# The last expert job's second layer in fp16 parts instead of fp32

## The chip, the cores and the metric

The kernel runs on the 8 cores of one Trainium2 chip. The batch of 16 is split over the cores, 2 sequences on each; the cores do not talk to each other. The metric is the device time in microseconds of the slowest core. Each core has TensorE (matrix multiplication), VectorE, ScalarE, GpSimd and SyncE (which here issues DMAs), each with its own stream of instructions; they meet at semaphores.

## The reference, cut to what matters

A block of cross attention and then a mixture of experts, each added to x through a tanh gate. The change is in the second part. It is computed for all eight experts and all tokens, and the two best experts of each token are then taken with weights (here as a sum over all eight in which the others have weight zero).

```python
x = x + tanh(g_xattn[0]) * attention(layernorm(x), ctx_1024, ...)     # 16 x 256 tokens, 1601 context rows
xt = layernorm(x)
probs = softmax(xt @ gate_w.T)                                        # 8 experts, the top 2 are taken
h = gelu(einsum('td,ndh->tnh', xt, w1) + b1)                          # 128 -> 512
out_all = einsum('tnh,nhd->tnd', h, w2) + b2                          # 512 -> 128
x = x + tanh(g_ffn[0]) * (selected out_all * top_w).sum()
```

## The kernel before, in words

The attention takes the first 350 us or so and is not touched. After it come 16 expert jobs on each core, NJOBS = 16: job n is sequence n // 8 (256 tokens, as two halves of 128) with expert n % 8.

A job has these steps, each one a function that is named here with its line:

- **up(n)**, TensorE, L944: the first layer. Four chunks of 128 hidden units, each with three fp16 products (L777 to L779: high x high, low x high, high x low), 12 matmuls with 256 columns.
- **gelu(n)**, ScalarE, L676: bias and gelu of the four chunks into an fp32 buffer `hid`, one of four (HBUF).
- **down(n)**, TensorE, L961 and L971: the second layer in fp32, 2 halves of the tokens x 4 chunks, 8 matmuls with 128 columns. The profile shows each as two passes.
- or, for jobs in SPLIT_JOBS, **hidden_parts(n)**, VectorE, L1345 on: a cast of the whole hidden tensor (128x1024) to fp16 (`hid_h`, L1352) and a subtraction that leaves the low part (`hid_l`, L1354), into one of three buffers (SPLIT); and then **down_split(n)**, TensorE, L975: 24 fp16 matmuls with 128 columns (L987 to L989).
- **accumulate(n)**, VectorE, L1370: two instructions, one for each half of the tokens, which multiply the result by the tokens' weight for this expert and add it to X. For jobs in SPLIT_JOBS the weight comes from `wscaled` (divided by the scale SW of the fp16 weights), else from `wsel`.

The results of odd and even jobs go to two banks of PSUM, pa1 and pa0. `take` (called at L965 and L977) makes TensorE wait until accumulate(n-2) has read the bank. The order on each engine is written out by hand. TensorE issues up(n+2), then the second layer of job n. VectorE, in turn n of its loop, does hidden_parts(n+2) where n+2 is in SPLIT_JOBS, then accumulate(n), then small work: after n=6 and n=12 the addition of the expert biases to X (add_biases, L1338), and some steps of the gate. accumulate(7) and accumulate(13) wait for that addition. The fp16 parts of the second layer's weights are made on ScalarE (down_high, L744) and VectorE (down_low, L1343) in the turns 0 to 5, for all eight experts.

At the end SyncE waits for the last accumulate and sends X out (L433).

Of the kernel before, what the change touches and what calls it, by code (L numbers as in the profile page):

```python
# [41 lines left out]
NE, HID = 8, 512  # L42
# [3 lines left out]
NJOBS = B * NE  # L46
# [45 lines left out]
W_AFTER = {4: (0, 1), 6: (2,), 7: (3,)}  # L92
W2_AFTER = 5
W_STEPS = {(6, 3): 0, (6, 8): 1, (7, 1): 2, (7, 4): 3, (7, 8): 4, (7, 10): 5}
SPLIT_JOBS = range(NE, NJOBS - 1)
W2_JOBS = {0: (0,), 1: (1,), 2: (2, 3), 3: (4,), 4: (5, 6), 5: (7,)}
W_JOBS = {1: 6, 2: 7}

# [27 lines left out]
def flamingo_block(nc, x, ctxT, mask, g_x, g_f, wq, wk, wv, wo2, bias_f, bias_far, gateT, w1, b1T, w2, b2,  # L126
# [8 lines left out]
    with ctx:  # L135
# [404 lines left out]
        def _(act):  # L540
# [126 lines left out]
            def gelu(n):  # L667
                e = n % NE
                if n - HBUF in SPLIT_JOBS:
                    act.wait_ge(s["hid_lo"], n - HBUF - NE + 1)  # L670
# [95 lines left out]
        def _(pe):  # L766
# [134 lines left out]
            def out_proj(u):  # L901
                take("mp", s["y_up"], u + 1)
                pe.wait_ge(s["on_up"], u + 1)
                if u == 0:
                    pe.wait_ge(s["const_in"], 16 * N_CONST)
                for q in range(QT):
                    for hh in range(2):
                        last = pe.matmul(mp[:, q * 128:(q + 1) * 128],  # L908
                                         onorm[:, hh * M + q * 128:hh * M + (q + 1) * 128],
                                         wo_sb[:, u % HKV * 2 + hh, :], start=(hh == 0), stop=(hh == 1))  # L910
                last.then_inc(s["wo_ps"], 1)
# [63 lines left out]
            def down_split(n):  # L975
                e, bk = n % NE, f"pa{n % 2}"
                take(bk, s["acc_up"], QT * (n + 1))  # L977
                pe.wait_ge(s["w2_hi"], e + 1)
                pe.wait_ge(s["w2_lo"], e + 1)
                pe.wait_ge(s["hid_hi"], n - NE + 1)  # L980
                pe.wait_ge(s["hid_lo"], n - NE + 1)
                hh, hl = hid_h[n % SPLIT], hid_l[n % SPLIT]
                for j in range(QT):
                    o = bank[bk][:, j * 128:(j + 1) * 128]
                    for c in range(HC):
                        t, w = slice(c * M + j * 128, c * M + (j + 1) * 128), slice((e * HC + c) * 128, (e * HC + c + 1) * 128)
                        pe.matmul(o, hh[:, t], W2h[:, w], start=(c == 0), stop=False)  # L987
                        pe.matmul(o, hl[:, t], W2h[:, w], start=False, stop=False)
                        last = pe.matmul(o, hh[:, t], W2l[:, w], start=False, stop=(c == HC - 1))  # L989
                last.then_inc(s["down_ps"], 1)  # L990
# [97 lines left out]
            for n in range(NJOBS):  # L1088
                if n + 2 < NJOBS:
                    up(n + 2)  # L1090
                if n == 1:
                    out_proj(UNITS - 1)
                if n in SPLIT_JOBS:
                    down_split(n)
# [18 lines left out]
        def _(dve):  # L1113
# [231 lines left out]
            def hidden_parts(n):  # L1345

                if n == NE:
                    dve.wait_ge(s["pv_ps"], KT * UNITS)
                if n >= NE + SPLIT:
                    dve.wait_ge(s["down_ps"], n - SPLIT + 1)  # L1350
                dve.wait_ge(s["gelu_up"], HC * (n + 1))
                dve.tensor_copy(hid_h[n % SPLIT], hid[n % HBUF]).then_inc(s["hid_hi"], 1)  # L1352
                dve.wait_ge(s["hid_hi"], n - NE + 1)
                dve.tensor_tensor(hid_l[n % SPLIT], hid[n % HBUF], hid_h[n % SPLIT], ALU.subtract).then_inc(s["hid_lo"], 1)  # L1354

            def accumulate(n):
# [8 lines left out]
                for j in range(QT):  # L1365
                    i = b * QT + j
                    if n:
                        dve.wait_ge(s["acc_up"], QT * (n - 1) + j + 1)
                    weight = wscaled[:, j, e:e + 1] if n in SPLIT_JOBS else wsel[:, i, e:e + 1]
                    dve.scalar_tensor_tensor(X[:, i, :], bank[f"pa{n % 2}"][:, j * 128:(j + 1) * 128],  # L1370
# [95 lines left out]
            for n in range(NJOBS):  # L1466
                if n + 2 in SPLIT_JOBS:
                    hidden_parts(n + 2)
# [81 lines left out]
```

## Time and profile before

| | |
|---|---|
| time, median of 3 runs | 400.68 us (400.61 to 401.26) |
| the profiled execution's own time | 402.79 us |
| its span, slowest core | 401.0 us (cores 397.1 to 401.0) |
| busy, TensorE matmul | 372.9 us (93%) |
| busy, TensorE weight load | 179.1 us (45%) |
| busy, VectorE | 298.8 us (75%) |
| busy, ScalarE | 199.4 us (50%) |
| busy, GpSimd | 282.8 us (71%) |

The span goes from the first to the last instruction of a core. PE is TensorE's matmul, PEld its weight load, DVE VectorE, ACT ScalarE, POOL GpSimd, SP SyncE. The ends of matmuls are modelled, so one matmul's time overlaps the next one's; what counts for a sequence of them is the distance between their starts. All rows are from the slowest core, core 0, and its times count from the start of its span.

### The profile page before, as it was taken

What the parts mean: (1) busy time and instruction counts of PE and PEld (TensorE: products, weight loads), DVE (VectorE), ACT (ScalarE), POOL (GpSimd) and SP (SyncE); (2) the same over time, 40 slices, a digit from 0 to 9 for tenths busy, and PEclk for the clock granted to TensorE, in tenths of its full rate; (3) what the DMA queues carried; (4) which work ended last, traced back from release to release, by engine and by line L of the source; (5) the groups of instructions that cost most, each with busy time, mean ns of one, the idle gap of its engine ahead of it and who ended that gap; (6) DMA issues with size and microseconds to landing.
All of it is one profiled execution on the core that took longest, in us unless ns stands there. A gap on an engine that the chain in (4) does not pass through costs nothing.

```text
span 401.0 us, 6212 instructions; the slowest of 8 cores (397.1 to 401.0 us)
## 1 busy us (share of the span) xinstructions
PE 372.9 (93%) x2150; PEld 179.1 (45%) x2150; DVE 298.8 (75%) x723; ACT 199.4 (50%) x282; POOL 282.8 (71%) x142
## 2 busy tenths in 40 slices
PE   0489879999999999999999999999999999979997
PEld 0376643433344334444442333324233323579986
DVE  6798888869685969386959695873977426885895
ACT  4263334355433543365326444533574586979552
POOL 9066248987999898859787987999699889620000
PEclk9999999999999999999999999999999999999999
DMA  6766640704400370304004606310500101000000
GB/s 130 262 196 157 201 138 0 220 31 113 157 1 2 82 199 0 80 2 157 2 1 85 197 0 185 120 38 23 188 0 2 53 0 55 1 2 2 0 15 16
DMA packets 13527, 31.19 MB, mean 78 GB/s; under 512 B 2052, under 2 KB 3342, under 8 KB 13496
## 3 DMA queue, kind: packets, MB, share of 16 engines
q1 hardware_dynamic: 13496, 30.80, 26.9%
q8 instruction: 17, 0.28, 0.3%
q14 instruction: 14, 0.11, 0.1%
HBM read 22.72 MB, written 0.33 MB: 57 GB/s over the span
## 4 chain that ended last, share of the span: by engine, by line
PE 79%; DVE 15%; issue 3%; DMA 1%; ACT 1%; DVEq 0%; SPq 0%; ACTq 0%
PE op L881 25%; PE pa L827 12%; PE st L856 11%; PE st L861 10%; PE mp L777 3%; DVE pm L1179 2%; PE pa L971 2%; PE mp L897 2%; DVE junk L1176 2%; PE mp L779 2%; PE mp L778 2%; DVE st L1201 2%; PE mp L908 2%; PE st L777 1%; DVE arena L1144 1%
## 5 line engine op out<-in xcount | busy, mean ns | idle before, releaser
L477 POOL TENSOR_TENSOR esum<-esum,E 128x1024 f32<-128x1024 f32 (+1 forms) x83 | 197.5, 2379 | 18.4 <-ACT E L605 10.7
L605 ACT ACTIVATE E<-st 128x1024 f32<-128x1024 f32 (+1 forms) x104 | 106.2, 1023 | 144.1 <-PE st L861 71.0
L881 PE MATMUL op<-E,V 128*64 128x512 f32 (+1 forms) x416 | 110.5, 614 | 0.0
L827 PE MATMUL pa<-K,Q 65*128 65x320 f16 x224 | 74.3, 337 | 0.9 <-issue 0.4
L856 PE MATMUL st<-Q,K 66*128 66x512 f16 (+1 forms) x208 | 73.2, 381 | 1.9 <-DMA Q<-mT 1.2
L1176 DVE CUSTOM_DVE_ANT_0 junk<-pa,WB 128x320 f32<-128x320 f32 x112 | 50.8, 488 | 27.2 <-PE pa L827 25.6
L1179 DVE TENSOR_REDUCE pm<-pa 128x1 f32<-128x481 f32 x112 | 68.4, 650 | 3.3 <-PE pa L827 1.2
L861 PE MATMUL st<-Q,K 128*128 128x512 f16 (+1 forms) x208 | 67.2, 379 | 0.0
L1201 DVE SCALAR_TENSOR_TENSOR st<-WB,anyb,st 128x512 f32<-128x512 f32 (+1 forms) x48 | 48.0, 1016 | 17.5 <-PE st L856 15.1
L827 PEld LDWEIGHTS pa<-K,Q 65*128 65x128 f16 x224 | 21.7, 97 | 62.2 <-DVE pm L1176 33.0
L881 PEld LDWEIGHTS op<-E,V 128*64 128x64 f32 (+1 forms) x416 | 21.7, 135 | 34.8 <-issue 31.4
L472 POOL TENSOR_TENSOR esum<-E 128x1024 f32<-128x1024 f32 x8 | 18.9, 2360 | 18.0 <-ACT E L605 18.0
L856 PEld LDWEIGHTS st<-Q,K 66*128 66x128 f16 (+1 forms) x208 | 19.5, 99 | 25.0 <-ACT E L605 9.8
L676 ACT ACTIVATE arena<-st,b_sb 128x256 f32<-128x256 f32 x64 | 25.1, 477 | 11.0 <-PE st L779 10.9
L861 PEld LDWEIGHTS st<-Q,K 128*128 128x128 f16 (+1 forms) x208 | 20.0, 99 | 21.7 <-issue 4.9
L460 POOL TENSOR_TENSOR arena<-arena 128x256 f32<-128x256 f32 (+1 forms) x14 | 9.8, 727 | 13.0 <-DVE arena L1144 13.0
L971 PE MATMUL pa<-arena 128*128 128x128 f32 x144 | 17.6, 275 | 0.0
L777 PE MATMUL st<-xnT,arena 128*128 128x256 f16 x64 | 17.5, 273 | 0.0
L778 PE MATMUL st<-xnT,arena 128*128 128x256 f16 x64 | 17.4, 273 | 0.0
L779 PE MATMUL st<-xnT,arena 128*128 128x256 f16 x64 | 17.4, 273 | 0.0
L777 PE MATMUL pa<-arena 128*128 128x256 f16 (+1 forms) x14 | 4.1, 300 | 13.9 <-DVE arena L1122 13.1
L484 POOL TENSOR_TENSOR arena<-arena 128x1024 f16<-128x1024 f32 (+1 forms) x8 | 13.8, 1730 | 4.4 <-ACT arena L566 4.4
(182 smaller groups left out, 561.2 us busy)
## 6 DMA issues: line engine op xcount, KB each, us to landing
WB<-bias_rel SPq DMA_DIRECT2D x8, 1536.0 KB, 7.7
K<-arena SPq DMA_DIRECT2D x23, 200.1 KB, 3.6
Q<-arena SPq DMA_DIRECT2D x23, 128.0 KB, 2.3
stage<-in_w SPq DMA_DIRECT2D x4, 512.0 KB, 3.7
arena<-in_w SPq DMA_DIRECT2D x4, 512.0 KB, 6.9
arena<-in_ctxT SPq DMA_DIRECT2D x2, 512.0 KB, 5.4
arena<-in_rope_k SPq DMA_DIRECT2D x2, 512.0 KB, 13.1
stage<-in_wq SPq DMA_DIRECT2D x2, 512.0 KB, 10.6
```

Source lines behind the costliest of these rows:

```text
L477: pool.tensor_tensor(acc[0:r], acc[0:r], E[0:r, n % ERING, :], ALU.add).then_inc(s["sum_up"], 1)
L605: act.activation(E[0:r, n % ERING, :], stp[n % 2][0:r, :], ACT.Exp).then_inc(s["e_up"], 1)
L777: pe.matmul(o, ah, bh, start=True, stop=False)
L778: pe.matmul(o, al, bh, start=False, stop=False)
L827: pe.matmul(bank[bk][:, 0:n], Q1[0:MROW + 1, g, hq * 128:(hq + 1) * 128], K1[0:MROW + 1, g, k0:k0 + n], start=True, stop=True).then_inc(s[ ...
L856: last = pe.matmul(o, K1[0:XROW + 1, g, k], Q1[0:XROW + 1, g, cols], start=first, stop=not first)
L861: last = pe.matmul(o, K2[:, g, k], Q2[:, g, cols], start=first, stop=not first)
L881: last = pe.matmul(op[hf * D:hf * D + D, :], V[0:r, b, t, g * D:(g + 1) * D], E[0:r, n % ERING, hf * 512:hf * 512 + 512], start=(t == 0), ...
L971: last = pe.matmul(bank[bk][:, j * 128:(j + 1) * 128], hid[n % HBUF][:, t], W2[:, w], start=(c == 0), stop=(c == HC - 1))
L1176: dve.tensor_tensor_reduce(junk[:, i % 2, 0:n], src, WB[v % 2][:, j, a:a + n], 1.0, -3.0e38, ALU.add, ALU.max, pm[:, hq, c:c + 1]).then_in ...
L1179: dve.tensor_reduce(pm[:, hq, c:c + 1], src, AX.X, ALU.max).then_inc(s["pa_max"], 1)
L1201: dve.scalar_tensor_tensor(p3, WB[u % 2][:, j0:j0 + nj, t * 128:t * 128 + w], anyb[:, b:b + 1], p3, ALU.mult, ALU.add).then_inc(s["bias_do ...
```

## The change

SPLIT_JOBS held the jobs 8 to 14. It now holds 8 to 15: the last job too runs hidden_parts(15), down_split(15) and an accumulate with `wscaled`.

```diff
@@ -92,7 +92,7 @@
 W_AFTER = {4: (0, 1), 6: (2,), 7: (3,)}
 W2_AFTER = 5
 W_STEPS = {(6, 3): 0, (6, 8): 1, (7, 1): 2, (7, 4): 3, (7, 8): 4, (7, 10): 5}
-SPLIT_JOBS = range(NE, NJOBS - 1)
+SPLIT_JOBS = range(NE, NJOBS)
 W2_JOBS = {0: (0,), 1: (1,), 2: (2, 3), 3: (4,), 4: (5, 6), 5: (7,)}
 W_JOBS = {1: 6, 2: 7}
```

The places that read it:

```python
# VectorE, L1345 on
def hidden_parts(n):
    if n == NE:
        dve.wait_ge(s["pv_ps"], KT * UNITS)
    if n >= NE + SPLIT:
        dve.wait_ge(s["down_ps"], n - SPLIT + 1)
    dve.wait_ge(s["gelu_up"], HC * (n + 1))
    dve.tensor_copy(hid_h[n % SPLIT], hid[n % HBUF]).then_inc(s["hid_hi"], 1)
    dve.wait_ge(s["hid_hi"], n - NE + 1)
    dve.tensor_tensor(hid_l[n % SPLIT], hid[n % HBUF], hid_h[n % SPLIT], ALU.subtract).then_inc(s["hid_lo"], 1)
...
for n in range(NJOBS):
    if n + 2 in SPLIT_JOBS:
        hidden_parts(n + 2)
    accumulate(n)
...
# TensorE
    if n in SPLIT_JOBS:
        down_split(n)
    else:
        down(n)
```

## Rows read from the trace of the kernel before

**Rows 1.** Spans and granted clock by core: the slowest and the fastest.
```profile
core 0: 401.0 us, clock 1.000
core 7: 397.1 us, clock 1.000
```

**Rows 2.** The chain of waits, its end: start us, us, what.
```profile
396.23 1.85 PE pa L971 x16
398.11 0.35 DVE X L1370
398.46 0.26 DVEq L135
```

**Rows 3.** Timeline of TensorE near the end: start us, us, engine line, operation, out<-in.
```profile
394.73 0.22 PE L987 MATMUL pa<-E,V 128*128 128x128 f16 x1
...
396.01 0.22 PE L989 MATMUL pa<-E,V 128*128 128x128 f16 x1
396.07 2.00 PE L971 MATMUL pa<-arena 128*128 128x128 f32 x16
```

**Rows 4.** Timeline of VectorE, from 376 us on.
```profile
376.62 0.42 DVE L1338 TENSOR_TENSOR X<-mp,X 128x256 f32<-128x256 f32 x1
376.96 0.17 DVE L1293 TENSOR_SCALAR ga<-wsel 128x16 f32<-128x16 f32 x1
...
384.02 0.60 DVE L1370 SCALAR_TENSOR_TENSOR X<-pa,wscaled,X 128x128 f32<-128x128 f32 x2
...
392.02 0.69 DVE L1352 CAST V<-arena 128x1024 f16<-128x1024 f32 x1
392.75 1.23 DVE L1354 TENSOR_TENSOR V<-arena,V 128x1024 f16<-128x1024 f32 x1
393.89 0.60 DVE L1370 SCALAR_TENSOR_TENSOR X<-pa,wscaled,X 128x128 f32<-128x128 f32 x2
394.60 0.42 DVE L1338 TENSOR_TENSOR X<-mp,X 128x256 f32<-128x256 f32 x1
395.11 0.61 DVE L1370 SCALAR_TENSOR_TENSOR X<-pa,wscaled,X 128x128 f32<-128x128 f32 x2
396.27 0.61 DVE L1370 SCALAR_TENSOR_TENSOR X<-pa,wscaled,X 128x128 f32<-128x128 f32 x2 [0.55 <-PE pa L989]
398.11 0.61 DVE L1370 SCALAR_TENSOR_TENSOR X<-pa,wsel,X 128x128 f32<-128x128 f32 x2 [1.23 <-PE pa L971]
```

**Rows 5.** Timeline of ScalarE, its last group.
```profile
392.99 1.57 ACT L676 ACTIVATE arena<-st,b_sb 128x256 f32<-128x256 f32 x4 [1.08 <-PE st L779]
```

**Rows 6.** Timeline of all engines around down_split(10), 384 to 386 us.
```profile
384.29 0.34 DVE L1370 SCALAR_TENSOR_TENSOR X<-pa,wscaled,X 128x128 f32<-128x128 f32 x1
...
384.68 0.10 PEld L987 LDWEIGHTS pa<-E,V 128*128 128x128 f16 x1 [0.35 <-DVE X L1370]
384.68 0.23 PE L987 MATMUL pa<-E,V 128*128 128x128 f16 x1
...
385.98 0.22 PE L989 MATMUL pa<-E,V 128*128 128x128 f16 x1
```

**Rows 7.** Timeline of TensorE around its pause before 357.5 us.
```profile
357.50 0.38 PE L932 MATMUL mp<-ident,wsel 128*8 128x128 f32 x2 [1.54 <-DVE X L1223]
357.71 0.27 PE L777 MATMUL st<-xnT,arena 128*128 128x256 f16 x1
357.82 0.27 PE L778 MATMUL st<-xnT,arena 128*128 128x256 f16 x1
```

**Rows 8.** Busy time after that pause: us, engines (instructions), PEclk, DMA share, GB/s.
```profile
357.50:358.90 1.40, 1.40 (x13) 1.25 (x14) 1.36 (x8) 0.44 (x3) 0.00 (x0) 1.00 0.05 12
```

**Rows 9.** Lines 744 and 1343, the parts of the second layer's weights.
```profile
L744 ACT ACTIVATE E<-arena x8: 613/636/697, 345.5 to 364.6; 128x512 f16<-128x512 f32 x8
L1343 DVE SCALAR_TENSOR_TENSOR E<-arena,E x8: 681/682/685, 356.4 to 371.4; 128x512 f16<-128x512 f32 x8
```

**Rows 10.** Timeline of SyncE's queue, the last issue.
```profile
398.74 0.38 SPq L433 DMA_DIRECT2D out<-X  x1
```

## The prediction

> **What bounds the kernel now.** I first read the spans by core: the slowest core takes 401.0 us, the fastest 397.1, all at a granted clock of 1.000 [rows 1]. The change touches only the last job of a chain that every core runs in the same order, so a shift of that chain moves all cores alike, the slowest included. Then I read the chain of waits at its end: 1.85 us of the fp32 matmuls of L971 (the second layer of job 15), one accumulation on VectorE, and the semaphore that lets the output leave [rows 2]. So the last second layer stands in full on the path, and TensorE is what bounds the end. The timeline of TensorE shows it packed up to there: down_split(14) starts at 394.73 and issues its last matmul at 396.01, and down(15) follows at 396.07 with no idle time noted [rows 3]. The timeline of VectorE shows who is next: it works without a gap through hidden_parts(14), accumulate(12), the addition of the expert biases and accumulate(13), and has its first idle time, 0.55 us, only before accumulate(14) [rows 4]. VectorE has some 0.55 + 1.23 us of slack in the last 3 us, and it is there that the change puts its work; the question is whether that slack lies early enough.
>
> **The change, part by part.**
>
> *TensorE, the matmuls.* down(15) is 8 fp32 matmuls, which the trace shows as 16 passes: from 396.07 to 398.07, the accumulation after it starting at 398.11 [rows 3, 4]. down_split(15) is 24 fp16 matmuls (2 halves of the tokens, 4 chunks of the hidden layer, 3 products). In down_split(10) their first starts at 384.68 and their last at 385.98 and lasts 0.22, so 1.30 + 0.22 = 1.52 us from first start to last end [rows 6]; against 2.00 that is 0.48 us saved, if TensorE could start at the same time. Steps between starts are 1.30/23 = 0.0565 us. The Trainium skill ("TensorE: Matmul & The Clock Gate", Back-to-back issue gap) puts a sustained stream of weight load and matmul pairs at N=128 at about 81 ns a matmul; by that the 24 would take 24 x 0.081 = 1.9 us, no saving, and the end would come some 0.6 us later than in the sum below. This trace disagrees: the same instructions start 1.30/23 = 0.057 us apart in job 10 and 1.28/23 = 0.056 in job 14 [rows 3, 6], so the row is taken.
>
> *ScalarE, GpSimd and the weights: nothing.* The fp16 parts of the second-layer weights are made for all eight experts already, eight conversions on each of two engines [rows 9], so expert 7's exist although no job used them. gelu(15) is the same, ends at 392.99 + 1.57 = 394.56 [rows 5], and no job comes after it that would wait for its buffer. The accumulation takes its factor from another small tensor of the same shape and costs the same.
>
> *VectorE: a conversion is added, ahead of accumulate(13).* In the loop, turn n=13 now begins with hidden_parts(15): a cast of 128x1024 and a subtraction of 128x1024. Its size is read from the pair for job 14: cast at 392.02, subtraction at 392.75, next accumulation at 393.89, so 1.87 us from its start to the start of what follows, and the subtraction's own end is 1.23 after its start [rows 4]. When does it start? The biases' addition starts at 394.60, and accumulate(13), which waits for it to be done because both write X, at 395.11, 0.51 later. The cast needs nothing from that addition; after the other addition of the same shape (376.62) an instruction without such a wait starts 0.34 later, at 376.96 [rows 4]. gelu(15) is done by 394.56, and down(12), whose buffer it reuses, long before. So the cast starts between 394.94 and 395.11. I take 394.94, the row of the same situation. Then:
> - subtraction starts at 394.94 + 0.73 = 395.67 and ends at 396.90;
> - accumulate(13) starts at 394.94 + 1.87 = 396.81, where it started at 395.11; its second half starts 0.27 later and takes 0.34 (384.02 for the pair, 384.29 + 0.34 for the second in job 8 [rows 4, 6]), so it ends at 397.42.
>
> *TensorE, the wait that is added.* down_split(15) waits for two things that are now late: the low part (396.90) and the bank pa1, which is free when accumulate(13) has read it (397.42). The later one decides. Behind this wait nothing else is queued on TensorE; behind its result there are accumulate(15) and SyncE's output DMA, issued at 398.74 [rows 10], which is the end of the kernel. Before, accumulate(13) was over by 395.72 and down(15) found its bank free; this is the cover that is gone. How fast TensorE starts after such a release is shown once: the second accumulation ends at 384.29 + 0.34 = 384.63 and the first weight load of down_split(10) starts at 384.68, after 0.35 us of idle time put down to that accumulation [rows 6]. So down_split(15) starts at 397.42 + 0.05 = 397.47, issues its last matmul at 398.77, which ends at 398.99, and accumulate(15) starts 0.04 later (396.01 + 0.22 = 396.23 against 396.27 for job 14 [rows 3, 4]), at 399.03. accumulate(14) starts near 397.3 and is done by then.
>
> *The sum.* accumulate(15) moves from 398.11 to 399.03: +0.92 us. Put differently: TensorE starts 1.40 us later and needs 0.48 less. With the cast at 395.11 it is +1.09. The output DMA and what follows keep their length. The profiled execution goes from a span of 401.0 to 401.9 (its own time 402.79 to 403.7); the runs without that profile, whose median is 400.68, lie 2.1 us below it, and as the difference sits in the program's order of waits I carry it over unchanged: 401.6.
>
> *The pause.* TensorE idles 397.47 - 396.07 = 1.40 us before its last 24 matmuls. After a pause of 1.54 us at 357.50 the next matmuls start 0.11 us apart as everywhere else, with the granted clock at 1.00 (the 2.4 GHz level) in the 1.4 us after it [rows 7, 8]. So I cost the pause at nothing beyond its length. If the clock fell to 1.2 GHz, the 24 starts would lie twice as far apart, an estimate of +1.3 us from their 1.30.
>
> **The rivals.**
>
> *Gained, as TensorE's work alone says.* If the conversion were hidden, the end would come 0.48 us earlier: 400.2. For it: VectorE's 1.78 us of idle time near the end hold the 1.87 us of a conversion almost whole. Against it: this idle time lies behind accumulate(13), and the conversion ahead of it. It decides at 396.07: accumulate(13) would have to be over by then, and it is forecast to be over at 397.42, 1.35 us too late. Even with the conversion's own end as the only condition (396.90) it would not do.
>
> *Released by the conversion alone.* If TensorE started right behind the low part, at 396.95, the end would be 0.52 us earlier than in my sum: +0.40, 401.1, which can't be told from no change. For it: the subtraction's end is the visible new dependency. Against it: `take` makes down_split(15) wait for accumulate(13) by its count, and down_split(10) was seen waiting for just this kind of release [rows 6].
>
> *The clock falls in the pause.* +0.92 + 1.30 = +2.2, 402.9. For it: TensorE would be idle at a point where it never was. Against it: the pause of 1.54 us above.
>
> *The change does not do what it says*, say the last job still in fp32: 400.7. The set that the diff widens decides the branch of the loop, the conversion and the factor together, so this is hardly possible.
>
> **How the numbers follow.** About 0.2%, or 0.8 us, is what a measurement of this kernel can tell from no change; the three runs shown lie 0.65 us apart. Chances: my forecast 0.79 (on its own between 401.4 and 401.9), release by the conversion alone 0.07, the clock 0.08, the gain 0.04, no effect 0.02. The forecast stands just above the bound of 0.8 us, so of its 0.79 I put 0.51 on slower by over 0.2% and 0.28 within. Slower: 0.51 + 0.08 = 0.59. Within: 0.28 + 0.07 + 0.02 = 0.37. Faster: 0.04. The range 400.9 to 402.4 holds the forecast with the runs' scatter and most of the release by the conversion, and leaves out the clock's case and the gain.
>
> **What would show it.** In the profile after: L971 with 128 fp32 passes instead of 144 and L987 to L989 with 64 matmuls each; eight casts and subtractions of 128x1024, the last cast 0.3 to 0.5 us after the biases' addition began; accumulate(13) 1.7 us later against that addition than now (2.2 instead of 0.51); a TensorE wait of about 1.4 us before the last L987, put down to L1370 and not to L1354; accumulate(15) starting 4.4 us after that addition, where it is now 3.5. The forecast is wrong if that last distance grows by less than 0.6 or more than 1.3 us, if the last L987 comes ahead of accumulate(13)'s end, or if a row shows a granted clock under 1.00 in the last 3 us.

## The result, and the profile after

The changed kernel takes 401.77 us (median of 20 runs) against 400.78 us of the kernel before (20 runs beside them): a ratio of 1.0025, 95% interval 1.0016 to 1.0034, so it is slower by 1.0 us (0.6 to 1.4 by the interval). The forecast was 401.6 us, +0.92.

The end of the kernel came out as worked out ahead. All distances below count from one instruction that no version changes, the start of the second addition of the expert biases (L1338, at 394.60 before and at 392.36 after), since executions differ by some 2 us in how they begin (told at the end of this document). VectorE in the changed kernel, start us, us, engine line, operation; it answers to [rows 4]:

```profile
392.36 0.42 DVE L1338 TENSOR_TENSOR X<-mp,X 128x256 f32<-128x256 f32 x1
392.70 0.68 DVE L1352 CAST V<-arena 128x1024 f16<-128x1024 f32 x1
393.42 1.23 DVE L1354 TENSOR_TENSOR V<-arena,V 128x1024 f16<-128x1024 f32 x1
394.56 1.12 DVE L1370 SCALAR_TENSOR_TENSOR X<-pa,wscaled,X 128x128 f32<-128x128 f32 x4
396.77 0.61 DVE L1370 SCALAR_TENSOR_TENSOR X<-pa,wscaled,X 128x128 f32<-128x128 f32 x2 [1.09 <-PE pa L989]
```

The cast and the subtraction of job 15 stand ahead of accumulate(13), which with accumulate(14) right behind it is now one group of four instructions. It starts 394.56 - 392.36 = 2.20 us after the addition, before it was 0.51. The timeline of TensorE, which answers to [rows 3], and under it that of its weight load, which answers to [rows 6]:

```profile
393.78 0.22 PE L989 MATMUL pa<-E,V 128*128 128x128 f16 x1
395.22 0.23 PE L987 MATMUL pa<-E,V 128*128 128x128 f16 x1 [1.23 <-DVE X L1370]
...
396.52 0.22 PE L989 MATMUL pa<-E,V 128*128 128x128 f16 x1
```

```profile
395.22 0.10 PEld L987 LDWEIGHTS pa<-E,V 128*128 128x128 f16 x1 [1.40 <-DVE X L1370]
```

Between the last matmul of down_split(14) and the first of down_split(15) TensorE waits for accumulate(13); the weight load's idle time gives the length of the wait, 1.40 us, as the modelled end of the matmul before hides part of it in the matmul's row (1.23). Then 24 starts in 1.30 us. The chain of waits (start us, us, what) runs through just these pieces, and where [rows 2] had 1.85 us of L971 it has VectorE:

```profile
392.70 0.69 DVE V L1352
393.42 0.07 DVE V L1354
393.48 1.08 issue
394.56 0.61 DVE X L1370 x2
395.22 0.23 PE pa L987
...
396.77 0.35 DVE X L1370
```

The 1.08 us of "issue" cover the time in which the subtraction still runs (it ends at 393.42 + 1.23 = 394.65); the accumulation waited for nothing but VectorE's own queue.

### The profile page after: what moved, and what is told of

Same layout as the page of the kernel before. It is cut to its first block, busy times and chain, and to the rows that moved or that the text cites. A ratio compares the mean times of both kernels' runs of the same rounds, so it can differ in the third digit from the quotient of the medians.

```text
span 399.7 us, 6232 instructions; the slowest of 8 cores (397.9 to 399.7 us)
## 1 busy us (share of the span) xinstructions
PE 372.5 (93%) x2158; PEld 178.7 (45%) x2158; DVE 300.3 (75%) x725; ACT 199.4 (50%) x282; POOL 282.5 (71%) x142
## 4 chain that ended last, share of the span: by engine, by line
PE 77%; DVE 12%; DMA 3%; issue 3%; ACT 2%; SPq 1%; DVEq 0%; ACTq 0%
PE op L881 25%; PE pa L827 12%; PE st L856 11%; PE st L861 11%; DMA stage<-in_wq 3%; PE mp L777 3%; DVE pm L1179 2%; PE mp L897 2%; DVE junk L1176 2%; PE mp L779 2%; PE mp L778 2%; PE pa L971 2%; PE mp L908 2%; DVE st L1201 2%; PE st L777 1%
## 5 line engine op out<-in xcount | busy, mean ns | idle before, releaser
L777 PE MATMUL mp<-arena 128*128 128x256 f16 (+2 forms) x56 | 14.7, 267 | 2.3 <-ACT V L587 1.0
```

Source lines behind the costliest of these rows:

```text
L777: pe.matmul(o, ah, bh, start=True, stop=False)
```

## Experiments

Theory: TensorE's last group starts at the later of two events, the low part of job 15 and the release of bank pa1 by accumulate(13), and the conversion's place on VectorE makes both late. It costs 1.40 us of start and brings 0.48 us of length. The first rival (A) is that the conversion fits into VectorE's idle time and only some wait is set badly; the second (B) that the loss lies in TensorE, in the fp16 products or after the pause. In the timelines of the experiments, the distance from the addition to the start of accumulate(15) is the measure ("the distance", 3.51 us before, 4.41 in the changed kernel); it does not depend on how an execution began, and the eight cores of a profile agree on it within 0.02 us (3.51 to 3.53 before, 4.41 and 4.42 in the changed kernel, and as closely in every experiment below). The times of whole runs stand beside it; their intervals are as wide as most of the effects here or wider, so the verdicts below rest on the traces unless it is said that the run times show it.

### Releasing the bank first

```diff
-                if n + 2 in SPLIT_JOBS:
+                if n + 2 in SPLIT_JOBS and n + 2 < NJOBS - 1:
                     hidden_parts(n + 2)
                 accumulate(n)
+                if n + 2 == NJOBS - 1:
+                    hidden_parts(n + 2)
```

> The changed kernel with one swap on VectorE: accumulate(13) comes ahead of hidden_parts(15). All distances are counted from the start of the last addition of the expert biases (L1338) to the start of accumulate(15); 3.51 us in the kernel before, 4.41 in the changed one. Theory (TensorE starts at the later of bank release and low part): the bank is free early, but the conversion starts 0.52 later, cast at 1.03, subtraction at 1.76 to 2.99, down_split(15) at 3.05, accumulate(15) at 4.61: 0.2 us later than the changed kernel, +1.1 us against the kernel before. The wait is then put down to L1354. Rival A (only the order ahead of accumulate(13) is at fault, the conversion itself would fit in the idle time): down_split(15) right behind down_split(14), distance near 3.0 to 3.5, no slower than before.

Measured: ratio to the kernel before 1.0025 (1.0007 to 1.0043). The timeline of VectorE, and then TensorE's matmul and weight load at the start of down_split(15):

```profile
391.91 0.43 DVE L1338 TENSOR_TENSOR X<-mp,X 128x256 f32<-128x256 f32 x1
...
392.95 0.68 DVE L1352 CAST V<-arena 128x1024 f16<-128x1024 f32 x1
393.67 1.22 DVE L1354 TENSOR_TENSOR V<-arena,V 128x1024 f16<-128x1024 f32 x1
...
396.57 0.61 DVE L1370 SCALAR_TENSOR_TENSOR X<-pa,wscaled,X 128x128 f32<-128x128 f32 x2 [1.16 <-PE pa L989]
```

```profile
395.04 0.22 PE L987 MATMUL pa<-E,V 128*128 128x128 f16 x1 [1.50 <-DVE V L1354]
```

```profile
395.00 0.10 PEld L987 LDWEIGHTS pa<-E,V 128*128 128x128 f16 x1 [1.64 <-issue]
```

The distance is 4.66 (4.61 expected), 0.25 more than in the changed kernel; the run times, 1.0025 for both, don't tell the two apart. The bank is free early, and TensorE now waits for the subtraction's end (394.89) and starts at 395.00. The matmul's row puts the wait down to L1354, as expected; the weight load's row names nothing ("issue"). Rival A, which wanted 3.0 to 3.5, falls: with either order one of the two conditions is late.

### A bank of its own

```diff
-                e, bk = n % NE, f"pa{n % 2}"
+                e, bk = n % NE, "op" if n == NJOBS - 1 else f"pa{n % 2}"      # down_split
...
-                    dve.scalar_tensor_tensor(X[:, i, :], bank[f"pa{n % 2}"][:, j * 128:(j + 1) * 128],
+                    dve.scalar_tensor_tensor(X[:, i, :], bank["op" if n == NJOBS - 1 else f"pa{n % 2}"][...],
```

> The changed kernel with down_split(15) in a PSUM bank of its own (op, idle since the attention), so that it does not wait for accumulate(13). Theory: the low part ends at 1.06 + 1.23 = 2.29 us after the biases' addition starts, TensorE starts at 2.34, accumulate(15) at 3.90: +0.4 us against the kernel before, 0.5 less than the changed one; the wait is about 0.9 us and put down to L1354. Rival A (the conversion fits, only the bank was late): distance 3.0 to 3.1, faster than before. Rival B (the loss is elsewhere, for instance in TensorE after its pause): distance stays at 4.4.

Measured: ratio 0.9992 (0.9973 to 1.0011). VectorE's timeline, and then TensorE's matmul and weight load:

```profile
393.43 0.42 DVE L1338 TENSOR_TENSOR X<-mp,X 128x256 f32<-128x256 f32 x1
...
394.49 1.22 DVE L1354 TENSOR_TENSOR V<-arena,V 128x1024 f16<-128x1024 f32 x1
...
397.40 0.61 DVE L1370 SCALAR_TENSOR_TENSOR X<-op,wscaled,X 128x128 f32<-128x128 f32 x2 [0.65 <-PE op L989]
```

```profile
395.86 0.22 PE L987 MATMUL op<-E,V 128*128 128x128 f16 x1 [0.80 <-DVE V L1354]
```

```profile
395.83 0.10 PEld L987 LDWEIGHTS op<-E,V 128*128 128x128 f16 x1 [0.95 <-issue]
```

The distance is 3.97, against 3.90 expected: 0.44 less than in the changed kernel and 0.46 more than before. So the bank's release was what decided in the changed kernel. Without it TensorE starts 2.40 us after the addition (395.83 - 393.43) instead of 2.86, right behind the low part, which is late as well. That it still costs against the kernel before is shown by the timeline only: the trace's +0.46 us is +0.11%, at the upper end of the run times' interval.

### The products alone

```diff
-                if n + 2 in SPLIT_JOBS:
+                if n + 2 in SPLIT_JOBS and n + 2 < NJOBS - 1:
                     hidden_parts(n + 2)
...
-                pe.wait_ge(s["hid_hi"], n - NE + 1)
-                pe.wait_ge(s["hid_lo"], n - NE + 1)
+                pe.wait_ge(s["hid_hi"], min(n, NJOBS - 2) - NE + 1)
+                pe.wait_ge(s["hid_lo"], min(n, NJOBS - 2) - NE + 1)
```

> The changed kernel without the conversion of job 15: its 24 fp16 products read the parts that job 12 left in the same buffer, so the result of the last job is another one. It is the price of TensorE's part alone. Theory: down_split(15) follows down_split(14) at once, distance 3.51 - 0.48 = 3.03, time -0.5 us against the kernel before (-0.12%). Rival (fp16 products with 128 columns are no cheaper than the fp32 ones once weight loads count, 81 ns each): distance 3.6 or more, no faster than before.

VectorE's timeline:

```profile
392.30 0.43 DVE L1338 TENSOR_TENSOR X<-mp,X 128x256 f32<-128x256 f32 x1
...
395.31 0.61 DVE L1370 SCALAR_TENSOR_TENSOR X<-pa,wscaled,X 128x128 f32<-128x128 f32 x2 [0.73 <-PE pa L989]
```

The distance is 3.01, 0.50 less than before. The fp16 products are worth what the sum gave them (0.48). The time (ratio 0.9993, 0.9970 to 1.0017) is compatible with -0.12% and too coarse to show it.

### The conversion alone, at two places

The kernel before, with the conversion of job 15 added and its second layer left in fp32. First at the place of the change:

```diff
-                if n + 2 in SPLIT_JOBS:
+                if n + 2 in SPLIT_JOBS or n + 2 == NJOBS - 1:
                     hidden_parts(n + 2)
                 accumulate(n)
```

> The kernel before with hidden_parts(15) added at the place where the change puts it, but the second layer of job 15 still in fp32 from the fp32 buffer; nothing reads the parts. Theory: accumulate(13) is late as in the changed kernel, down(15) waits for its bank until 2.86 us after the biases' addition starts, and needs 2.04 to accumulate(15): 4.90, +1.4 us against the kernel before (+0.35%). Then this and the products alone (-0.48) add up to the change's +0.9. Rival A (VectorE's idle time hides the conversion): 3.51, no slower.

The timeline of VectorE, and then of the weight load of down(15):

```profile
392.21 0.42 DVE L1338 TENSOR_TENSOR X<-mp,X 128x256 f32<-128x256 f32 x1
...
397.16 0.61 DVE L1370 SCALAR_TENSOR_TENSOR X<-pa,wsel,X 128x128 f32<-128x128 f32 x2 [1.63 <-PE pa L971]
```

```profile
395.07 1.86 PEld L971 LDWEIGHTS pa<-arena 128*128 128x128 f32 x16 [1.40 <-DVE X L1370]
```

The distance is 4.95, +1.44 us, with the same wait of 1.40 us for L1370 although nothing reads the parts. The ratio is 1.0028 (0.9991 to 1.0064), which alone would not exclude that nothing changed. With the products alone it adds up: +1.44 - 0.50 = +0.94, where the whole change has +0.90.

Then behind accumulate(13):

```diff
                 accumulate(n)
+                if n + 2 == NJOBS - 1:
+                    hidden_parts(n + 2)
```

> The kernel before with hidden_parts(15) added on VectorE behind accumulate(13), the second layer of job 15 still in fp32 from the fp32 buffer; nothing reads the parts. It asks whether VectorE has the room at all. Theory: cast at 1.03 and subtraction at 1.76 to 2.99 us after the biases' addition starts, accumulate(14) at 2.90, done before accumulate(15) is due; distance stays 3.51, no change in time. Against the same instructions two places earlier (expected 4.90) the difference is only the place. Rival (any 1.9 us of VectorE work this close to the end costs): 4.9 here too, +1.4 us.

The timeline of VectorE:

```profile
393.19 0.42 DVE L1338 TENSOR_TENSOR X<-mp,X 128x256 f32<-128x256 f32 x1
393.71 0.61 DVE L1370 SCALAR_TENSOR_TENSOR X<-pa,wscaled,X 128x128 f32<-128x128 f32 x2
394.23 0.68 DVE L1352 CAST V<-arena 128x1024 f16<-128x1024 f32 x1
394.95 1.23 DVE L1354 TENSOR_TENSOR V<-arena,V 128x1024 f16<-128x1024 f32 x1
...
396.71 0.61 DVE L1370 SCALAR_TENSOR_TENSOR X<-pa,wsel,X 128x128 f32<-128x128 f32 x2
```

The distance is 3.52: the same two instructions cost nothing (ratio 1.0002, 0.9991 to 1.0013). VectorE has the room; it lies behind the point at which the result is needed. The idle time that accumulate(14) and accumulate(15) had ahead of them in [rows 4] is gone, the conversion fills it.

### The same choice one job earlier

```diff
-SPLIT_JOBS = range(NE, NJOBS - 1)
+SPLIT_JOBS = range(NE, NJOBS - 2)
```

> The kernel before with job 14 back in fp32 too (SPLIT_JOBS 8 to 13), so the same choice one job earlier. Counted from the first matmul of down_split(13) to the start of accumulate(15): 4.72 us in the kernel before. Theory: job 14's conversion ended at 393.98 and its bank was read by 394.49, both ahead of down_split(14)'s turn at 394.73, so there the fp16 parts are free and TensorE's saving counts in full: without them 4.72 + 0.45 = 5.17, +0.45 us. Rival (the conversions as a whole hold up VectorE, and one less of them is a gain): 4.7 or less, no slower than before.

The timelines of VectorE (accumulate(15)) and of TensorE (the first matmul of down_split(13), then both fp32 jobs together):

```profile
396.62 0.61 DVE L1370 SCALAR_TENSOR_TENSOR X<-pa,wsel,X 128x128 f32<-128x128 f32 x2 [1.18 <-PE pa L971]
```

```profile
391.45 0.22 PE L987 MATMUL pa<-E,V 128*128 128x128 f16 x1
...
392.79 3.79 PE L971 MATMUL pa<-arena 128*128 128x128 f32 x32
```

396.62 - 391.45 = 5.17, against 398.11 - 393.39 = 4.72 before: 0.45 us more. (The addition of the biases can't be the base here: without job 14's conversion VectorE comes to it earlier, 5.56 us ahead of accumulate(15).) So the fp16 parts of job 14 do earn TensorE's saving in full; its conversion was over ahead of TensorE's turn. The ratio is 1.0004 (0.9990 to 1.0018): the trace's +0.11% lies inside, and so does no change. By the rows, what sets the two jobs apart is the time between the end of gelu and TensorE's turn. In the kernel before, gelu(14) on ScalarE was this row:

```profile
390.34 1.57 ACT L676 ACTIVATE arena<-st,b_sb 128x256 f32<-128x256 f32 x4 [1.82 <-PE st L779]
```

It ends at 391.91, 2.82 us ahead of down_split(14) at 394.73 [rows 3], since up(15) and down_split(13) stand between them on TensorE; gelu(15) ends at 394.56 [rows 5], only 1.51 us ahead of down(15)'s turn, since no further first layer follows. A conversion takes 1.95 us from the cast's start to the subtraction's end (392.70 to 394.65 in the changed kernel), which fits into the first time and not into the second.

### The conversion shortened: the cast on ScalarE

```diff
+                if n == NJOBS - 1:                                            # ScalarE, behind gelu(15)
+                    act.wait_ge(s["down_ps"], n - SPLIT + 1)
+                    act.wait_ge(s["gelu_up"], HC * (n + 1))
+                    act.activation(hid_h[n % SPLIT], hid[n % HBUF], ACT.Copy).then_inc(s["last_hi"], 1)
...
                 accumulate(n)                                                 # VectorE
+                if n + 2 == NJOBS - 1:
+                    low_part(n + 2)            # waits for last_hi, then the subtraction as in hidden_parts
```

> The changed kernel with job 15's cast on ScalarE, which has no work left after gelu(15), and the subtraction on VectorE behind accumulate(13). Estimate of the cast from the exponential of 128x1024, 1.02 us: it ends about 1.1 us after the biases' addition starts, accumulate(13) is over at 1.12, the subtraction runs 1.15 to 2.38, TensorE starts at 2.43, accumulate(15) at 3.99. Theory: +0.5 us against the kernel before, 0.4 less than the changed one; whatever shortens the chain gelu, cast, subtraction, bank is gained one for one until TensorE's start falls to 1.47, where down(14) ends. Rival (the cast isn't what counts, since the bank decides): distance as with the bank released early, below 3.6.

Timelines of VectorE, ScalarE and the weight load (the lines have moved by a few; L1342 is the addition, L1378 the accumulation, L1362 the subtraction):

```profile
392.79 0.42 DVE L1342 TENSOR_TENSOR X<-mp,X 128x256 f32<-128x256 f32 x1
393.31 0.61 DVE L1378 SCALAR_TENSOR_TENSOR X<-pa,wscaled,X 128x128 f32<-128x128 f32 x2
393.94 1.23 DVE L1362 TENSOR_TENSOR V<-arena,V 128x1024 f16<-128x1024 f32 x1
...
396.85 0.61 DVE L1378 SCALAR_TENSOR_TENSOR X<-pa,wscaled,X 128x128 f32<-128x128 f32 x2 [1.16 <-PE pa L993]
```

```profile
392.85 1.06 ACT L766 ACTIVATE V<-arena 128x1024 f16<-128x1024 f32 x1
```

```profile
395.28 0.10 PEld L991 LDWEIGHTS pa<-E,V 128*128 128x128 f16 x1 [1.03 <-issue]
```

The cast is off VectorE (1.06 us on ScalarE), the distance is 4.06 (3.99 expected), 0.35 less than in the changed kernel and 0.55 more than before; the ratio is 1.0020 (1.0007 to 1.0033). The chain gelu, cast, subtraction is too long even spread over two engines: TensorE starts 2.49 us after the addition; in the kernel before it starts at 1.47. Its wait is now one for the subtraction (the matmul's row has 0.89 us put down to L1362).

### Finishing the last job in halves

If neither order helps, the chain has to be cut. Job 15 is then done by halves of the tokens: the first half's result goes to bank op, the second's to pa1, each with a signal of its own, accumulate(15) takes each half as it comes, and the last output is sent in two DMAs. First with the last job in fp32, from the kernel before:

```diff
+            def down_last():                   # fp32; in the other version the three fp16 products
+                ...
+                for j in range(QT):
+                    bk = ("op", "pa1")[j]
+                    ...
+                    last.then_inc(s["down_ps" if j else "half_ps"], 1)
...
+            for j in range(QT):                # SyncE
+                sp.wait_ge(s["acc_up"], QT * (NJOBS - 1) + j + 1)
+                sp.dma_start(out[1, j * 128:(j + 1) * 128, :], X[:, QT + j, :]).then_inc(s["out_done"], 16)
```

> The kernel before with its last job finished in two halves of the tokens: the fp32 second layer of the first half goes to the idle bank op and signals by itself, accumulate(15) takes each half when it is there, and the output of the second sequence leaves in two DMAs of 64 KB. Expected: the first accumulation starts 0.9 us earlier, the second at 3.51 us after the biases' addition starts, where the pair started before, so X is complete 0.27 us sooner, and the last DMA is half as large (1.8 us to landing for 128 KB; between the same and half): -0.3 to -1.0 us, most likely -0.4. Rival (the end is set by fixed costs of the output DMA, two issues of 0.38 us each in a row): 0 to +0.1.

Then in fp16 parts, with the cast by halves on ScalarE and two subtractions on VectorE behind accumulate(13) (`half` takes the columns of one half of the tokens):

```diff
+                    for j in range(QT):                                       # ScalarE, behind gelu(15)
+                        act.activation(half(hid_h[n % SPLIT], j), half(hid[n % HBUF], j), ACT.Copy).then_inc(s["last_hi"], 1)
...
+                for j in range(QT):                                           # VectorE, behind accumulate(13)
+                    dve.wait_ge(s["last_hi"], 1 + j)
+                    dve.tensor_tensor(half(hid_l[n % SPLIT], j), half(hid[n % HBUF], j), half(hid_h[n % SPLIT], j),
+                                      ALU.subtract).then_inc(s["hid_lo"], 1)
```

> As the one with two halves in fp32, but from the changed kernel: job 15 in fp16 parts, ScalarE casts one half of the tokens after the other (2 x 0.64 us from gelu's end, 0.0 to 1.3 us after the biases' addition starts), VectorE does accumulate(13) and then the two subtractions of 512 columns (0.69 us each by (1.23 + overhead)/2: 1.03 to 1.72 and to 2.35), TensorE the first half from 1.8 and the second from 2.4, its last accumulation starts near 3.35. Theory: 0.15 us sooner than the fp32 halves, -0.5 us against the kernel before: the fp16 parts pay only when the conversion is taken off the path. Rival: strided halves or the shared timing make the conversions longer, and it comes out no better than the fp32 halves.

VectorE in the fp32 version, addition and accumulate(15):

```profile
393.35 0.43 DVE L1356 TENSOR_TENSOR X<-mp,X 128x256 f32<-128x256 f32 x1
...
395.97 0.35 DVE L1391 SCALAR_TENSOR_TENSOR X<-op,wsel,X 128x128 f32<-128x128 f32 x1 [0.34 <-PE op L1005]
396.87 0.35 DVE L1391 SCALAR_TENSOR_TENSOR X<-pa,wsel,X 128x128 f32<-128x128 f32 x1 [0.54 <-PE pa L1005]
```

In the fp16 version, VectorE, and then TensorE's first matmul of job 15:

```profile
392.35 0.42 DVE L1367 TENSOR_TENSOR X<-mp,X 128x256 f32<-128x256 f32 x1
...
393.39 1.28 DVE L1389 TENSOR_TENSOR V<-arena,V 128x512 f16<-128x512 f32 x2
...
395.11 0.34 DVE L1409 SCALAR_TENSOR_TENSOR X<-op,wscaled,X 128x128 f32<-128x128 f32 x1
395.76 0.35 DVE L1409 SCALAR_TENSOR_TENSOR X<-pa,wscaled,X 128x128 f32<-128x128 f32 x1 [0.30 <-PE pa L1017]
```

```profile
394.22 0.22 PE L1015 MATMUL op<-E,V 128*128 128x128 f16 x1 [0.23 <-DVE V L1389]
```

X is complete 4.12 us after the addition before (398.11 + 0.61 - 394.60), 3.87 with the fp32 halves and 3.76 with the fp16 halves; the span ends 6.4, 5.85 and 5.75 us after it. TensorE's pause before the first half is down to 0.23 us by the matmul's row, where the changed kernel had 1.23. Run times: the fp32 halves 0.9995 (0.9980 to 1.0010), not told apart from the kernel before; the fp16 halves 0.9979 (0.9963 to 0.9995), the only version faster than both kernels, 400.04 us against 400.83 of the runs beside it. By the traces only 0.11 us of this is owed to the fp16 parts, and the rest comes from the halves and would hold for fp32 too. The run times don't bear out this division: the fp32 halves came to 400.68 us, 0.64 above the fp16 halves, with 12 runs of each, and where the difference to 0.11 comes from is not shown.

A last run sends the last output in one DMA again:

```diff
-            for j in range(QT):
-                sp.wait_ge(s["acc_up"], QT * (NJOBS - 1) + j + 1)
-                sp.dma_start(out[1, j * 128:(j + 1) * 128, :], X[:, QT + j, :]).then_inc(s["out_done"], 16)
+            sp.wait_ge(s["acc_up"], QT * NJOBS)
+            sp.dma_start(out[1].rearrange("(q p) d -> p q d", p=128), X[:, QT:2 * QT, :]).then_inc(s["out_done"], 16)
```

> The fp16 kernel with halves and ScalarE's cast, but the second sequence leaves in one DMA of 128 KB as in the kernel before. Expected: X complete 0.36 us sooner than before, as with two DMAs (3.76 us after the biases' addition starts, 4.12 before), the span's end 0.36 us sooner instead of 0.65: the smaller last DMA (1.6 us to landing against 1.8 to 1.9) then makes up the rest. Rival (two DMAs bring nothing, the end is fixed by the issue): the end as with two DMAs, 5.75 us after the addition starts.

The timeline of VectorE, the addition and the last accumulation:

```profile
392.18 0.42 DVE L1366 TENSOR_TENSOR X<-mp,X 128x256 f32<-128x256 f32 x1
...
395.59 0.35 DVE L1408 SCALAR_TENSOR_TENSOR X<-pa,wscaled,X 128x128 f32<-128x128 f32 x1 [0.30 <-PE pa L1016]
```

X is complete at 3.76 as with two DMAs, and the span (398.3) ends 6.12 after the addition: 0.37 later than with two. The eight cores agree: 6.02 to 6.13 with one DMA, 5.73 to 5.79 with two. So of the 0.65 us that the end moved, about 0.3 is the halves and 0.3 to 0.4 comes with the second DMA. Of this, 0.2 is the smaller transfer's time to landing (1.6 us instead of 1.8); what makes the rest is not shown. The ratio, 0.9995 (0.9981 to 1.0008), does not exclude that nothing changed.

## Why the prediction held, step by step

| step | forecast, us after the addition | changed kernel |
|---|---|---|
| cast of job 15 starts | 0.34 | 0.34 |
| subtraction starts, ends | 1.07, 2.30 | 1.06, 2.29 |
| accumulate(13) starts | 2.21 | 2.20 |
| down_split(15) starts | 2.87 | 2.86 |
| its last matmul starts | 4.17 | 4.16 |
| accumulate(15) starts | 4.43 | 4.41 |
| against before (3.51) | +0.92 | +0.90 |

- **What bounds the end.** Right: TensorE was packed and VectorE next; adding on VectorE made TensorE wait (L1370 as the releaser, 1.40 us).
- **The start of the cast.** The choice between 0.34 (no wait) and 0.51 (a wait for the addition) was right for 0.34.
- **Which wait decides.** Right: the bank, shown by giving job 15 another one (-0.44 us). The forecast gave 0.52 for this difference; that was 0.08 too much, mostly because a release by the subtraction takes longer than one by the accumulation (below).
- **TensorE's part.** Forecast -0.48, measured alone -0.50; the 24 starts from 395.22 to 396.52 are 57 ns apart, at a granted clock of 1.00. The Trainium skill ("TensorE: Matmul & The Clock Gate", Back-to-back issue gap) gives about 81 ns a matmul for such a stream. This trace disagrees: by that figure the distance would have been 5.0, an estimate, and it was 4.41.
- **The pause costs nothing more.** Right for the time: the granted clock was 1.00 through the wait and the last group. The sign that was named for being wrong, however, was put too widely ("a granted clock under 1.00 in the last 3 us"): the clock did fall, after TensorE's last work, where it costs nothing. It is no mark of the change either, since two cores of the kernel before show 0.95 over their last 3 us. Busy time by stretch (us, PE, PEld, DVE, ACT, POOL busy, PEclk, DMA share, GB/s), the wait, the last group, and what follows:

```profile
393.80:395.20 1.40, 0.20 (x4) 0.02 (x1) 1.40 (x4) 0.00 (x0) 0.00 (x0) 1.00 0.00 0
395.20:396.80 1.60, 1.51 (x24) 1.34 (x24) 0.51 (x3) 0.00 (x0) 0.00 (x0) 1.00 0.00 0
398.00:399.70 1.70, 0.00 (x0) 0.00 (x0) 0.00 (x0) 0.00 (x0) 0.00 (x0) 0.74 0.26 77
```

- **The profiled execution.** Wrong: it was put at a span of 401.9 and came out at 399.7. The step that failed is that its beginning would be like that of the profile before; it was 2.2 us shorter ahead of the change, which the prediction took for equal. The difference of the medians, +1.0 against +0.92, is not touched by it; that the two lie within 0.1 us is closer than runs with an interval from 0.6 to 1.4 can confirm, while the trace's +0.90 does.
- **The chances.** Of the forecast's own 0.79, 0.28 stood on a change too small to tell, because the effect lay at the bound of 0.8 us. The 20 runs of each kernel put it at 1.0: that the kernel became slower is shown, that it is by more than 0.8 us is not.

## What to carry to other kernels

The last job of a pipeline is not like the others: work that is hidden behind the next job's matmuls stands on the path there. The same cheaper multiplication with the same conversion ahead of it gained 0.45 us in job 14 and cost 0.9 us in job 15. The jobs before 14 were not tried one by one; among them the kernel before shows one wait of TensorE for VectorE, 0.35 us in job 10 [rows 6]. Idle time of an engine near the end is room only if it lies ahead of the moment when the result is needed; the same conversion, its result unused, cost 1.44 us on one side of an accumulation and nothing on the other. To shorten such an end, cut the last job in pieces that signal by themselves, and send the output in pieces too: together, and in fp16 parts, this gained 0.8 us in the run times; what each piece gives is known from the traces alone.

## What the runs showed of the hardware that was not expected

A release of TensorE by the subtraction took 0.11 to 0.12 us from the instruction's end to the weight load (394.89 to 395.00 with the bank first, 395.71 to 395.83 with the bank of its own, 395.17 to 395.28 with the cast on ScalarE), one by the accumulation 0.05 (before, [rows 6], and in the changed kernel, 395.17 to 395.22). The wait for the accumulation is the first of five in down_split and the one for the subtraction the last; whether their order or the length of the instruction makes the difference was not tried.

How an execution begins moved core 0's span by 2 us between these two profiles. ScalarE's conversion of the context's second part, which waits for a DMA, starts at 18.58 us in the kernel before and here in the changed one:

```profile
16.71 0.69 ACT L551 ACTIVATE arena<-arena 128x577 f16<-128x577 f32 x1 [1.94 <-DMA arena<-in_ctxT]
```

This is 1.9 of the 2.2 us by which the addition of the biases is earlier, in instructions that both kernels share; the whole 2.2 us are also why the spans of single profiles (399.7 against 401.0) have the opposite sign of the change.
